# Slot attention with a mixture of experts: query weights loaded later, one half's squares on VectorE, new orders

### What does this kernel compute?

```python
Pn = rmsnorm(P, input_norm_w)            # P: (32, 1500, 128)
k_proj = Pn @ Wk.T
v_proj = Pn @ Wv.T
for _ in range(3):
    sn = rmsnorm(slots, slot_norm_w)     # slots: (32, 56, 128)
    q_proj = sn @ Wq.T
    scores = jnp.einsum('bkd,bmd->bkm', q_proj, k_proj) * SCALE
    attn = jax.nn.softmax(scores, axis=-2)
    attn = attn / (jnp.sum(attn, axis=-1, keepdims=True) + EPS)
    updates = jnp.einsum('bkm,bmd->bkd', attn, v_proj)
    slots = gru_cell(updates, slots, gru_wih, gru_whh, gru_bih, gru_bhh)
...
for eid in range(e):                     # router: softmax, the two best of 8
    w = jnp.sum(jnp.where(idx == eid, vals, jnp.zeros((), x.dtype)), axis=-1)
    h = jax.nn.gelu(x_flat @ w1[eid].T, approximate=False)
    out = out + w[:, None] * (h @ w2[eid].T)
```

### What does the change do?

The load of the query, key and value weights is issued by ScalarE's queue once the first half of context has landed (before: at the start). The first half's squares and sums are made by VectorE, row by row, with an accumulating instruction; ScalarE no longer squares that half. The memset of the padding of `hidden` moves to the start of GpSimd's list. All five lists are ordered anew; shown are the new functions and the parts at the start and around the router, the rest is of the same kind.

```diff
+SUMS_AT_ONCE = (0,)
...
             turn_ctx(0, HI)
-            spread_first_rstd()
             turn_ctx(0, LO)
             turn_ctx(1, HI)
+            spread_first_rstd()
+            value_gate_product()
             turn_ctx(1, LO)
-            value_gate_product()
-            gates_of_slots(0)
+            scores(0, 0)
             turn_ctx(2, HI)
-            scores(0, 0)
             turn_ctx(2, LO)
+            scores(0, 1)
             turn_ctx(3, HI)
-            scores(0, 1)
             scores(1, 0)
             shift(0, 0)
+            shift(0, 1)
+            turn_ctx(3, LO)
+            gates_of_slots(0)
             gates_of_slots(1)
...
             turn_ffn_input(0)
             gates_of_updates(11)
+            up(0)
             router_logits(0)
-            up(0)
             up(1)
             up(2)
+            up(3)
+            down(0)
             turn_slots(1)
-            down(0)
-            up(3)
             up(4)
             up(5)
             down(1)
             up(6)
             down(2)
+            down(3)
+            turn_ffn_input(1)
...
+            def load_query_weights():
+                act.wait_ge(ctx_loaded[0], DMA)
+                act.dma_start(qkv_sb[:].rearrange("p k d -> p (k d)"), wqkv).then_inc(qkv_loaded, DMA)
...
             act.dma_start(small_sb[:], small).then_inc(small_loaded, DMA)
-            act.dma_start(qkv_sb[:].rearrange("p k d -> p (k d)"), wqkv).then_inc(qkv_loaded, DMA)
             load_table(SQRT)
-            square_ctx(0)
-            square_first_h()
+            load_query_weights()
             square_ctx(1)
             root_ctx(0)
+            square_first_h()
             root_ctx(1)
             square_ctx(2)
+            first_h_hi()
+            square_ctx(3)
             copy_first_q()
-            square_ctx(3)
+            rows_hi(0)
+            rows_hi(1)
+            root_batch(1)
             slot_weights_hi()
-            rows_hi(0)
-            first_h_hi()
-            root_batch(1)
+            square_ctx(4)
             copy_turned(0, HI)
-            square_ctx(4)
-            rows_hi(1)
             square_ctx(5)
-            square_ctx(6)
-            square_ctx(7)
-            root_batch(2)
             copy_turned(1, HI)
             rows_hi(2)
+            root_batch(2)
+            square_ctx(6)
             rows_hi(3)
             value_weights()
...
             pool.wait_ge(consts_ready, 1)
+            clear_hidden()
             rstd_rows(2, 0, 2)
+            first_h_lo()
             first_rstd_h()
...
             def sum_squares(j):
-                dve.wait_ge(squared, j + 1)
+                dve.wait_ge(squared, j + 1 - sum(k < j for k in SUMS_AT_ONCE))
                 nc.vector.tensor_reduce(ssq[:, j], squares(j), AX_X, ALU.add).then_inc(ssq_ready, 1)
+
+            def square_and_sum(j):
+                dve.wait_ge(ctx_loaded[j if j < 2 else j // 2 + 1], (3 if j >= HALVES - 2 else 1) * DMA)
+                for c in range(HALF):
+                    row = half_of(ctx_raw, j)[:, c, :]
+                    ins = nc.vector.scalar_tensor_tensor(out=squares(j)[:, c, :], in0=row, scalar=CTX_UP ** -2.0, in1=row,
+                                                         op0=ALU.mult, op1=ALU.mult, accum_out=ssq[:, j, c:c + 1])
+                ins.then_inc(ssq_ready, 1)
...
             first_statistics()
+            half_constants()
+            norm_first_slots()
+            square_and_sum(0)
             scale_vectors()
-            norm_first_slots()
-            half_constants()
             copy_first_slots()
-            sum_squares(0)
-            scale_query_key()
             sum_squares(1)
             refine_rstd(0)
             refine_rstd(1)
+            scale_query_key()
             scale_ctx(0)
+            sum_squares(2)
             scale_ctx(1)
             first_sums_of_squares()
-            sum_squares(2)
             sum_squares(3)
             rows_lo(0)
             refine_batch(1)
...
             weights_lo(10)
+            ffn_input_lo(0)
             reset_slots(10)
-            ffn_input_lo(0)
             before_candidate(10)
             weights_lo(11)
             shift_logits(0)
             reset_slots(11)
+            before_candidate(11)
             scale_candidate(10)
-            before_candidate(11)
+            hidden_lo(0)
             scale_candidate(11)
             new_slots(10)
             new_slots(11)
-            hidden_lo(0)
+            hidden_lo(1)
             route(0, 0)
             route(0, 1)
-            hidden_lo(1)
             hidden_lo(2)
```

More of the change, by code:

```diff
@@ L511, in _ @@
             scores(3, 0)
+            turn_ctx(7, LO)
             gates_of_slots(2)
-            turn_ctx(7, LO)
             gates_of_updates(1)
-            shift(3, 0)
-            scores(3, 1)
             update_hi(2, 0)
             queries(4)
+            scores(3, 1)
+            shift(3, 0)
             update_hi(2, 1)
@@ L531, in _ @@
             shift(4, 0)
+            update_lo(3, 0)
             update_hi(3, 1)
-            update_lo(3, 0)
             update_lo(3, 1)
             shift(4, 1)
+            gates_of_slots(4)
+            queries(6)
             scores(5, 0)
-            queries(6)
-            gates_of_slots(4)
             gates_of_updates(3)
@@ L542, in _ @@
             shift(5, 0)
+            update_hi(4, 0)
+            shift(5, 1)
             gates_of_slots(5)
-            update_hi(4, 0)
             update_hi(4, 1)
             update_lo(4, 0)
-            shift(5, 1)
             update_lo(4, 1)
-            queries(7)
             scores(6, 0)
             scores(6, 1)
+            queries(7)
             gates_of_updates(4)
+            shift(6, 0)
+            gates_of_slots(6)
             spread_rstd(7)
-            gates_of_slots(6)
-            shift(6, 0)
+            shift(6, 1)
             update_hi(5, 0)
-            shift(6, 1)
+            update_hi(5, 1)
             update_lo(5, 0)
-            update_hi(5, 1)
+            scores(7, 0)
             update_lo(5, 1)
-            scores(7, 0)
             scores(7, 1)
             queries(8)
+            gates_of_slots(7)
             shift(7, 0)
             gates_of_updates(5)
-            gates_of_slots(7)
+            spread_rstd(8)
             shift(7, 1)
-            spread_rstd(8)
             update_hi(6, 0)
@@ L579, in _ @@
             spread_rstd(9)
+            update_lo(7, 0)
+            shift(8, 1)
+            gates_of_slots(8)
             update_hi(7, 1)
-            gates_of_slots(8)
-            shift(8, 1)
-            update_lo(7, 0)
             update_lo(7, 1)
+            gates_of_slots(9)
             scores(9, 0)
-            scores(9, 1)
             queries(10)
             gates_of_updates(7)
+            scores(9, 1)
             shift(9, 0)
-            shift(9, 1)
             spread_rstd(10)
@@ L593, in _ @@
             update_lo(8, 0)
-            gates_of_slots(9)
             update_hi(8, 1)
+            shift(9, 1)
+            update_lo(8, 1)
             scores(10, 0)
-            update_lo(8, 1)
             queries(11)
@@ L600, in _ @@
             shift(10, 0)
+            gates_of_updates(8)
+            spread_rstd(11)
             update_hi(9, 0)
-            spread_rstd(11)
-            gates_of_updates(8)
+            update_lo(9, 0)
             update_hi(9, 1)
-            update_lo(9, 0)
             scores(11, 0)
+            update_lo(9, 1)
             shift(10, 1)
-            update_lo(9, 1)
             scores(11, 1)
             shift(11, 0)
+            gates_of_updates(9)
             gates_of_slots(10)
+            gates_of_slots(11)
             shift(11, 1)
-            gates_of_updates(9)
             update_hi(10, 0)
-            gates_of_slots(11)
             update_hi(10, 1)
@@ L620, in _ @@
             update_hi(11, 0)
+            update_hi(11, 1)
             update_lo(11, 0)
-            update_hi(11, 1)
             update_lo(11, 1)
@@ L638, in _ @@
             down(2)
+            down(3)
+            turn_ffn_input(1)
             up(7)
-            turn_ffn_input(1)
-            down(3)
             down(4)
             up(8)
+            router_logits(1)
             up(9)
-            router_logits(1)
+            up(10)
             down(5)
-            up(10)
             down(6)
@@ L650, in _ @@
             down(7)
+            down(8)
             up(12)
-            down(8)
+            down(9)
             up(13)
             up(14)
-            down(9)
             down(10)
@@ L830, in _ @@
             weights_hi(0)
+            square_ctx(7)
             copy_turned(2, HI)
@@ L836, in _ @@
             exponentials(0, 0)
+            exponentials(0, 1)
             copy_turned(3, HI)
-            halve_ghn(0)
             copy_turned(3, LO)
-            exponentials(0, 1)
+            exponentials(1, 0)
+            weights_hi(1)
             copy_turned(4, HI)
             rows_hi(5)
```

(257 more changed lines are left out.)

15 lines of the change are left out of this document (5 added, 10 removed).

### What does the profiler show before the change?

One profiled execution on the slowest core, in us unless ns is written; L12 is line 12 of the kernel. 1 busy time (PEld: TensorE's weight loads), 2 busy tenths in 40 slices (PEclk: granted clock), 3 DMA queues, 4 the chain that ended last, 5 costly groups with the idle time before them and its releaser, 6 DMA issues.

```text
span 120.9 us, 5697 instructions; the slowest of 8 cores (118.9 to 120.9 us)
## 1 busy us (share of the span) xinstructions
PE 94.6 (78%) x1920; PEld 85.0 (70%) x1920; DVE 97.9 (81%) x312; ACT 88.0 (73%) x243; POOL 67.7 (56%) x104
## 2 busy tenths in 40 slices
PE   0028065588579999999999899999696997999991
PEld 0005043367469989899887898888695987899981
DVE  0446798989899988898989978898987569998792
ACT  3015749789999988778878894979885688877820
POOL 3200044859759679887987987899982602005000
PEclk9999999999999999999999999999999589999999
DMA  1799999999000000000000000000000000000000
GB/s 44 85 298 303 338 244 291 407 309 323 35 5 0 5 5 5 3 5 5 0 8 0 8 5 0 5 8 0 8 3 0 5 3 5 0 5 0 24 0 22
DMA packets 2268, 8.53 MB, mean 71 GB/s; under 512 B 384, under 2 KB 960, under 8 KB 1728
## 3 DMA queue, kind: packets, MB, share of 16 engines
q1 hardware_dynamic: 1952, 7.96, 22.1%
q10 hardware_dynamic: 288, 0.20, 0.8%
HBM read 8.05 MB, written 0.11 MB: 68 GB/s over the span
## 4 chain that ended last, share of the span: by engine, by line
PE 54%; issue 13%; DVE 12%; DMA 9%; ACT 7%; POOL 1%; SPq 1%; DVEq 1%; ACTq 0%; POOLq 0%
PE unit_ps L462 9%; DMA ctx_raw<-ctx 9%; PE score_ps L353 8%; PE score_ps L447 7%; PE unit_ps L411 5%; PE unit_ps L388 5%; PE unit_ps L333 2%; PE unit_ps L400 2%; PE unit_ps L290 2%; PE score_ps L361 2%; PE unit_ps L393 2%; PE unit_ps L403 2%; PE unit_ps L339 2%; ACT ctx_cols L671 2%; DVE ctx_rows L1233 2%
## 5 line engine op out<-in xcount | busy, mean ns | idle before, releaser
L1084 POOL TENSOR_TENSOR attn<-soft,attn 125x336 f16<-125x336 f32 x24 | 20.1, 841 | 3.6 <-ACT attn L752 3.2
L290 PE MATMUL unit_ps<-ident,ctx_rows 128*128 128x128 f16 x96 | 9.3, 245 | 9.1 <-ACT ctx_rows L691 5.4
L353 PE MATMUL score_ps<-qk,ctx_cols 128*128 128x56 f16 x432 | 14.4, 187 | 0.9 <-ACT ctx_cols L695 0.4
L290 PEld LDWEIGHTS unit_ps<-ident,ctx_rows 128*128 128x128 f16 x96 | 6.7, 108 | 11.2 <-issue 11.1
L353 PEld LDWEIGHTS score_ps<-qk,ctx_cols 128*128 128x128 f16 x432 | 13.1, 96 | 1.6 <-issue 1.3
L447 PE MATMUL score_ps<-ycols,w_t 128*128 128x112 f16 x192 | 12.8, 228 | 0.9 <-DVE hidden L1369 0.7
L1043 POOL TENSOR_TENSOR ctx_raw<-ctx_raw,ctx_rstd 128x768 f32<-128x768 f32 x6 | 10.6, 1770 | 5.0 <-DVE ctx_rstd L1222 3.2
L462 PE MATMUL unit_ps<-w_t,hidden 128*128 128x128 f16 x192 | 12.8, 219 | 0.2 <-issue 0.2
L1283 DVE SCALAR_TENSOR_TENSOR soft<-score_ps,rden 125x336 f32<-125x336 f32 x24 | 11.9, 501 | 1.1 <-DVE rden L1277 0.5
L752 ACT CAST attn<-soft 125x336 f16<-125x336 f32 x24 | 11.2, 471 | 2.2 <-DVE soft L1283 1.8
L1273 DVE TENSOR_REDUCE den<-score_ps 125x6 f32<-125x336 f32 x24 | 11.9, 495 | 1.1 <-ACT score_ps L747 1.1
(11 more groups left out here) (142 smaller groups left out, 259.9 us busy)
## 6 DMA issues: line engine op xcount, KB each, us to landing
w_raw<-w1t SPq DMA_DIRECT2D x2, 1024.0 KB, 17.9
w_raw<-w2t SPq DMA_DIRECT2D x2, 1024.0 KB, 21.8
ctx_raw<-ctx SPq DMA_DIRECT2D x2, 768.0 KB, 12.2
ctx_raw<-ctx SPq DMA_DIRECT2D x2, 384.0 KB, 7.7
ctx_raw<-ctx SPq DMA_DIRECT2D x1, 672.0 KB
gru_sb<-gru_wt SPq DMA_DIRECT2D x1, 384.0 KB, 11.0
qkv_sb<-wqkv ACTq DMA_DIRECT2D x1, 192.0 KB, 7.9
x_in<-x SPq DMA_DIRECT2D x1, 112.0 KB, 2.7
```

Source lines behind the costliest of these rows:

```text
L290: mm = pe.transpose(bank[:, c * D:(c + 1) * D], ctx_rows[:, j // 2, part, (j % 2) * HALF + c, :], ident16[:, :])
L353: mm = pe.matmul(score_ps[:, 2 * (s % 2) + half, c * SLOTS:(c + 1) * SLOTS], ctx_cols[:, 2 * b + half, cp, c, :], qk[:, qp, b, :], start=( ...
L1084: nc.gpsimd.tensor_tensor(attn[0:TP, s % ARING, LO, chunks_of(half)], soft[0:TP, s % SRING, chunks_of(half)], attn[0:TP, s % ARING, HI, ch ...
```

### What were the times without the change?

| | |
|---|---|
| time, median of 3 runs | 123.07 us (122.28 to 123.27) |
| profiled execution, its own time | 122.45 us |
| span of its slowest core | 120.9 us (cores 118.9 to 120.9 us) |
| busy TensorE / VectorE / ScalarE / GpSimd | 94.6 / 97.9 / 88.0 / 67.7 us |
| chain that ended last: PE / issue / DVE / DMA / ACT | 54 / 13 / 12 / 9 / 7% |

### What was predicted before the run?

It took the start, where transfers and the first scaling hold TensorE back, and the passage from attention to experts as setting the time; 0.3 + 0.7 + 0.4 = 1.4 us off 123.07, about 121.8 us, range 119.2 to 124.3.

### What happened to the run time?

Run time went up by 3.3%.

| | before | after |
|---|---|---|
| time, median (all runs) | 123.17 us (122.28 to 124.03, 4 runs) | 127.56 us (126.44 to 128.49, 4 runs) |
| ratio to before, 95% interval | | 1.0326 [1.0197, 1.0456] |
| span of the slowest core, profiled | 120.9 us | 126.4 us |
| median span of the eight cores | 119.75 us | 123.85 us |
| product of query and key weights starts, by core | 7.1 to 9.6 us | 15.4 to 18.6 us |

The account below looks back on a forecast made before the run.

Parts of the forecast that it names:

- Its way to a loss: Late query weights hold the first scaling back 1 us, new order opens another microsecond of waits in the middle: 124.8 us.
- the query weights now land around 12 to 13 us: At the start: landing time given for the later-issued load, whose scaling stands ahead of the first scaling of context.
- 9.53 us: At the start, in the profile before: the time at which query and key weights were said to be needed.
- the start 0.3 us gained: Start of the kernel, up to the first scaling of context: the whole effect there counted as 0.3 us off.
- The first half sooner by 0.6 us: At the start: with 192 KB loaded behind it, context's first half lands about 0.6 us sooner, estimated at 311 GB/s.
- its squares on VectorE in 1.2 to 1.5 us: First half of context: ScalarE's 0.84 us pass and VectorE's 0.95 us sum become six VectorE pieces, 1.2 to 1.5 us.
- 0.7 us at the router: Passage from attention to experts: hidden-layer residue goes ahead of the router on VectorE, saving TensorE's 0.71 us wait, counted 0.7.
- 0.4 us, a quarter of what the lower clock was reckoned to cost: TensorE from 94 to 101 us, granted clock 0.76: a quarter of the 1.7 us lost counted as gained.
- The reordered middle as nothing: Middle of the kernel, VectorE and TensorE both nearly full: the new order there counted as no gain.

### Why was the prediction wrong?

It forecast 121.8 us, faster (its three terms, 0.3, 0.7 and 0.4 us, give 121.7); the kernel took 127.56 us. Its way to a loss, 1 us at the start and another microsecond in the middle, gives 125.1 us on 123.07 rather than the 124.8 that it names, and both lie above the top of its range, 124.3 us. The main cause is the late load of the query, key and value weights: with that load put back to the start and nothing else, the changed kernel took 123.34 us, 1.0028 [0.9995, 1.0061] of the kernel before, and with the late load alone the kernel before took 130.15 us, 1.0658 of its time.

- **The step that failed: "the query weights now land around 12 to 13 us".** Their product starts at 15.4 to 18.6 us on the eight cores. That is some 4 to 5 us, given without a source, for a load of 192 KB issued near 8 us; it took 10.59 us on the slowest core, and 9.2 to 10.6 us on the eight. In the profile before, the same load had taken 7.9 us from issue to landing, and 7.9 us after 7.85 us is already 15.8 us. I also read 9.53 us, the start of the product there, as the time at which the weights are needed; TensorE had by then waited 2.22 us for them, so their landing set that start.
- **The same step, in the sum.** I saw that the scaling of the query weights stands ahead of the first scaling of context in VectorE's list, and still gave the start 0.3 us gained. Measured in the changed kernel, the first scaling starts 1.21 us after the product; by that, a product at 12 to 13 us would have put it at some 13.2 to 14.2 us, about where it was before (14.13 us on the slowest core), so what failed is the time of the load. In the median over the cores, the first scaling went from 13.05 to 17.7 us, 4.65 us later; the first scores came 3.15 us later, and the spans ended 4.1 us later. The prediction named this mechanism as its strongest way to a loss, with 1 us for it.
- **Nothing took it back.** The changed kernel against the same kernel with the load at the start, medians over the cores: first scaling 4.1 us later, first scores 3.95 us later, last instruction 3.65 us later. In this kernel a delay at the start goes through to the end almost whole. Within the changed kernel the core whose weights landed last (product at 18.6 us) has the longest span, 126.4 us, and the core with the earliest (15.4 us) the shortest, 122.9 us.
- **The first half sooner by 0.6 us, and its squares on VectorE in 1.2 to 1.5 us: both came, and neither showed in the time.** Work on it began 1.2 us sooner in the median over the cores (6.8 against 8.0 us), of which the load's place made 1.0 us (7.8 us with the load back at the start); the six pieces took 1.36 us (7.88 to 9.24 us). What follows in VectorE's list waits for the second half and for the weights.
- **0.7 us at the router: did not come.** The residue of the hidden layer for which TensorE had waited went ahead of the router on VectorE, the next one stood behind it, and TensorE waited 0.75 us there instead of 0.71 us (0.97 us with the load at the start).
- **0.4 us, a quarter of what the lower clock was reckoned to cost: not seen.** From 99 to 106 us the slowest core of the changed kernel has a mean granted clock of 0.76, as from 94 to 101 us before, so part of the stretch at 1.2 GHz and the rest at 2.4 GHz. With the load at the start only 2 of 8 cores had a mean clock under 0.99 in the profiled execution, against 6 before. That is one execution of each: over all that ran side by side it is 50 of 80 cores with the load at the start and 93 of 152 in the kernel before, some 62 and 61%.
- **The reordered middle as nothing: right for the sum of all that is left.** With the load at the start the ratio is 1.0028, and that holds all of it. The first scores there came 0.8 us sooner than before (23.8 against 24.6 us), but the cores ended no sooner (120.2 against 119.75 us).

Where the 10.59 us went is in the records of the DMA queues, SyncE's (q1) and ScalarE's (q10): packets, MB, share of 16 engines. First the whole run of the changed kernel, then its slowest core from the issue of the load to 11.97 us, then from 11.97 to 17.00 us:

```profile
q1 hardware_dynamic: 1952, 7.96, 20.6%
...
q10 hardware_dynamic: 288, 0.20, 0.7%
...
q1 hardware_dynamic: 284, 1.20, 99.4%
...
q1 hardware_dynamic: 255, 1.32, 87.6%
q10 hardware_dynamic: 142, 0.20, 15.4%
```

The load is 144 of the 288 packets of ScalarE's queue: with the load issued by SyncE that queue has 144 packets and 0.01 MB left. None of the 144 starts in the first 4.1 us after the issue, in which 284 packets of SyncE's go; then nearly all go in 5.0 us, and the landing comes 1.4 us behind them. SyncE had issued nearly all of its 7.96 MB when ScalarE issued the load. In medians over the eight cores the load took 9.8 us, against 6.6 us in the kernel before: from the issue to the first packet 4.2 us, against 1.6 us, and from the first to the last packet 4.3 us, against 4.2 us. So the late load moved as fast as the early one once it had begun, and most of what it lost it lost before its first packet. No run shows why that packet waits.

One packet of SyncE's queue (4.1 KB on average) for each one of the load (1.4 KB) would be 144 times 5.5 KB, 0.8 MB, or 2.7 us at the 288 GB/s of 8 to 13 us, an estimate. The Trainium skill ("DMA: Bandwidth & Descriptors", section "Queues, rings and completion order") says that each DMA engine takes turns between the queues that have work, a packet at a time. By that rule the load should have taken the 2.7 us of the estimate, if the page's packets are those that the profile counts; the trace has no turn for the load in the first 4.1 us and 255 packets to 142 after that. The measured 10.59 us decides, and the rule alone is not a safe price for a late load.

Open is also what costs 2 to 3% where the work on the query weights stands behind the first scaling of context in the lists. Such a kernel took 1.0209 of the time of the kernel before with the late load and 1.0318 with the load at the start. VectorE's wait of 1.50 us before the first queries is in both, but no run took it away alone.

### What carries over to other kernels?

Price a load from the row that has it, issue to landing, at the queue depth that it will meet, and add that to the new issue time; a small load issued behind several MB of others can take longer than when it was issued first (here 9.2 to 10.6 us against 5.5 to 7.9 us). Then read what stands behind its consumer in each engine's list: an engine that works through its list in order stops everything behind a wait, however little the waited-for work weighs: here VectorE stood still for 5.97 us ahead of an instruction of 0.35 us. A load can be put behind others by the order of the issues, without a wait for their landing: placed between the two halves of context on SyncE's queue it cost nothing, 0.9986 [0.9949, 1.0024].

### What did the hardware show that I had not expected?

Over the eight cores the 192 KB landed 5.7 to 7.3 us after the issue when ScalarE issued them at the start, 5.1 to 6.4 us when SyncE issued them between the halves, and 9.2 to 10.6 us in the changed kernel, where ScalarE issued them after the first half had landed (5.9 to 7.9 us), although the DMA engines of its slowest core moved 284 GB/s between the issue and the landing. In that kernel the first packet of the load started 3.8 to 4.8 us after the issue.

The first two ranges, close together on two queues, agree with what the Trainium skill says in "DMA: Bandwidth & Descriptors", section "Issuing engines are not separate DMA queues": transfers from all issuing engines run on the same 16 DMA engines and interleave.

The accumulating instruction on VectorE comes as a pair: 284 ns for 128 x 128 values and 80 ns to read the accumulator, overlapped to 0.21 us from one start to the next in the changed kernel.
